# Gram products in quarters of 32 channels, with rearranged waits and a mixing bias on TensorE

**Trace summary.** The page is one execution under the profiler, slowest core; times in us unless marked ns, Lnnn a source line. Parts: engine busy times, 40 slices in busy tenths (PEclk is TensorE's granted clock), DMA queues, the critical chain, the costliest instruction groups (busy, mean ns, idle before and its releaser), DMA issues.

```text
span 295.7 us, 11267 instructions
## 1 busy us (share of the span) xinstructions
PE 253.6 (86%) x4908; PEld 176.6 (60%) x4908; DVE 204.4 (69%) x420; ACT 173.8 (59%) x318; POOL 87.2 (29%) x92
## 2 busy tenths in 40 slices
PE   3399999998978948797679899999799879998991
PEld 1179766677744737675568788877677733233331
DVE  0597509788882698977995756676668787497661
ACT  0545688758383632783547567766787557655541
POOL 9573743322111312121724853323122000000000
PEclk9869999999995997997889999999999999999998
DMA  8999980000000000000000000000000000010102
GB/s 178 332 334 334 321 182 3 0 3 4 0 2 0 3 4 2 3 4 2 3 2 4 4 2 6 4 6 2 4 2 4 2 2 4 0 28 2 28 2 57
DMA packets 16704, 13.94 MB, mean 47 GB/s; under 512 B 4112, under 2 KB 16400, under 8 KB 16528
## 3 DMA queue, kind: packets, MB, share of 16 engines
q1 hardware_dynamic: 10128, 7.87, 9.8%
q10 hardware_dynamic: 6528, 5.36, 6.5%
HBM read 12.39 MB, written 0.84 MB: 45 GB/s over the span
## 4 chain that ended last, share of the span: by engine, by line
PE 63%; DVE 23%; issue 4%; ACT 4%; DMA 2%; POOL 1%; ACTq 1%; DVEq 0%
PE banks L1200 13%; PE banks L1448 9%; PE banks L1432 6%; PE banks L1461 4%; PE banks L1478 4%; PE banks L1267 3%; PE banks L1246 3%; DVE pixels L947 3%; PE banks L1565 2%; DVE pixels L943 2%; PE banks L1581 2%; PE banks L1621 2%; DMA pixels<-in_x_dram 2%; PE banks L1234 1%; DVE pixels L933 1%
## 5 line engine op out<-in xcount | busy, mean ns | idle before, releaser
L313 POOL TENSOR_TENSOR qbd<-q,weights 128x448 f32<-128x448 f32 x32 | 32.2, 1012 | 77.5 <-PE banks L1432 77.2
L1448 PE MATMUL banks<-pixels,convw 64*64 64x204 f32 x768 | 43.6, 355 | 10.4 <-DVE pixels L947 10.4
L1200 PE MATMUL banks<-pixels,weights 128*64 128x204 f32 x416 | 39.2, 349 | 5.3 <-ACT pixels L449 5.3
L1200 PEld LDWEIGHTS banks<-pixels,weights 128*64 128x64 f32 x416 | 32.3, 142 | 12.9 <-issue 8.1
L252 DVE COPY pixels<-pixels 64x1368 f32<-64x1368 f32 x16 | 29.8, 1862 | 13.9 <-DMA pixels<-in_x_dram 13.6
L1448 PEld LDWEIGHTS banks<-pixels,convw 64*64 64x64 f32 x768 | 30.8, 139 | 14.0 <-issue 11.8
L943 DVE TENSOR_REDUCE pixels<-banks 128x8 f32<-128x408 f32 x32 | 18.6, 581 | 24.3 <-PE banks L1448 23.1
L1432 PE MATMUL banks<-kbd,qbd 64*64 64x102 f32 x1024 | 30.9, 258 | 1.6 <-ACT pixels L574 0.9
L588 ACT ACTIVATE pixels<-banks 115x512 f32<-115x512 f32 x32 | 19.1, 597 | 18.6 <-PE banks L1461 18.5
L252 POOL COPY pixels<-pixels 64x1368 f32<-64x1368 f32 x8 | 24.2, 3028 | 17.9 <-DMA pixels<-in_x_dram 9.4
L1432 PEld LDWEIGHTS banks<-kbd,qbd 64*64 64x64 f32 x1024 | 24.7, 135 | 6.4 <-issue 4.8
(11 more groups left out here) (202 smaller groups left out, 461.2 us busy)
## 6 DMA issues: line engine op xcount, KB each, us to landing
pixels<-in_x_dram ACTq DMA_DIRECT2D x24, 218.0 KB, 10.2
pixels<-in_x_dram SPq DMA_DIRECT2D x24, 218.0 KB, 11.1
weights<-in_w_dram SPq DMA_DIRECT2D x1, 1200.0 KB, 14.1
out_dram<-pixels SPq DMA_DIRECT2D x8, 102.0 KB
weights<-in_w_dram SPq DMA_DIRECT2D x1, 432.0 KB, 4.1
```

The lines of the kernel that those rows point to most:

```text
L313: pool.tensor_tensor(qbd[u][:, :].rearrange("p (c h i) -> p c h i", c=QB, h=H), qv.unsqueeze(2).to_broadcast([128, QB, H, NI]), w("headmas ...
L1200: last = nc.tensor.matmul(bank[g % 2][64 * half:64 * half + 64, (e % 2) * SN:(e % 2 + 1) * SN], w("tok")[:, v * C:(v + 1) * C], src, start ...
L1448: last = nc.tensor.matmul(bank[2 + r][64 * to:64 * to + 64, 0:4 * N], convw[64 * r:64 * r + 64, k * HI:(k + 1) * HI], src[64 * r:64 * r + ...
```

**Old kernel.**

- measured time, median of 2 runs: 306.46 us (305.97 to 306.95)
- profiled execution, its own time: 297.51 us
- its span: 295.7 us
- TensorE matmul, busy: 253.6 us, 86%
- VectorE, busy: 204.4 us, 69%
- ScalarE, busy: 173.8 us, 59%
- GpSimd, busy: 87.2 us, 29%
- chain that ended last, by engine: PE 63%; DVE 23%; issue 4%; ACT 4%; DMA 2%
- embedding done, first Gram products: until about 68 us
- second masks and sums of Gram products: 104.4 to 111.3 us
- pipeline of pairs: 106 to about 243 us

**Task.**

```python
qkv = (x @ w_qkv.T + b_qkv).reshape(b, n, 3, h, hd).transpose(2, 0, 3, 1, 4)
q, k, v = (qkv[0], qkv[1], qkv[2])
qgr, _ = jnp.linalg.qr(q)
kgr, _ = jnp.linalg.qr(k)
attn_grass = jnp.einsum('bhnd,bhmd->bhnm', qgr, kgr) ** 2 * grassman_scale
dots = jnp.einsum('bhnd,bhmd->bhnm', q, k)
attn_eucl = dots * scale
attn_riem = dots ** 2 * riem_scale
a = jnp.concatenate([attn_eucl, attn_riem, attn_grass], axis=1)
inv = (bn_gamma * jax.lax.rsqrt(bn_var + BN_EPS))[:, None, None]
a = (a - bn_mean[:, None, None]) * inv + bn_beta[:, None, None]
a = jnp.einsum('oc,bcnm->bonm', conv_w, a) + conv_b[None, :, None, None]
a = jax.nn.softmax(a, axis=-1)
out = jnp.einsum('bhnm,bhmd->bhnd', a, v)
```

**Change tried.** Six things change together:

- The Gram products are made as 32x32 quarters (four of them for each 128 rows instead of two of 64x64), so that a Gram tile is 128x128 instead of 128x256, and masks and sums run over 4 heads instead of 8. The mask is a new `own_head`. The masks and sums of the second half are one pair of instructions over 1024 columns instead of two pairs.
- The value products of groups 2 and 3 (`group_values`) move from pipeline steps 1 and 3 into the front, to banks 2 and 3.
- ScalarE evicts the first tokens of the second half before it loads its logarithm table.
- The selection `select_q_and_k(0)` stands ahead of the tokens BT+4.
- GpSimd's block queries of pairs 3 to 11 also wait until VectorE has done the factorisation parts that stand ahead of a given row maximum.
- For the first 13 pairs TensorE adds the mixing bias by 4 more matmul calls (a diagonal matrix times ones), and VectorE leaves out one small instruction in each row maximum and subtracts with a plain TENSOR_TENSOR.

```diff
--- before.py
+++ after.py
@@ -47,6 +47,7 @@
 WROWS = 64 + EW * 2
 TILES_AT = (6, 8, 12, 12)
 VW = 3 * D
+QH, QC = H // 2, C // 2
 
 
 
@@ -58,6 +59,26 @@
 ROUTE_ALL = ROUTE_RANKED + 8
 TINY = 2.0 ** -126
 
+
+
+FACTOR_PARTS = {1: ((), (2,)), 2: ((3,), (4,)), 3: ((5,), (6,)), 4: ((), (7,)),
+                5: ((8,), ()), 6: ((9,), (10,)), 7: ((11,), (12,)), 8: ((13,), (14,)), 9: ((15,), ())}
+ELIMINATE, SCALE, SIGNS = 4, 2, 5
+
+
+def parts_before_max(s):
+
+    parts = [i for t in range(1, s + 1) for i in FACTOR_PARTS.get(t, ((), ()))[0]]
+    parts += [i for t in range(1, s) for i in FACTOR_PARTS.get(t, ((), ()))[1]]
+    i = min(max(parts + [1]), 2 * D - 2)
+    if i < D - 1:
+        return "elim", (D - 1) * ELIMINATE + SCALE + (i + 1) * ELIMINATE
+    if i == D - 1:
+        return "elim", 2 * ((D - 1) * ELIMINATE + SCALE)
+    return "lu", (D - 1) * SIGNS + 2 + (i - D + 1) * SIGNS
+
+
+BIASED = 13
 
 
 def _columns():
@@ -118,7 +139,8 @@
         turned = sb("turned", [128, 128])
         sq = sb("square", [128, 2 * GN])
         rstd = sb("rstd", [128, 2 * GN])
-        convw = sb("convw", [2 * HI, 3 * HI])
+        convw = sb("convw", [2 * HI, 4 * HI])
+        bias_ones = sb("bias_ones", [2 * HI, 4 * N])
         mixc = sb("mixc", [2 * HI, 16])
         qbd = [sb(f"qbd{u}", [128, QB * HI]) for u in range(2)]
         pr = [sb(f"probs{u}", [128, NC4 * 128]) for u in range(2)]
@@ -152,9 +174,10 @@
 
 
         qk_tok = [part(0, 4 * 128) for _ in range(2)]
-        gmask = [part(0, 4 * C) for _ in range(2)]
+        gmask = [part(0, 4 * QC) for _ in range(2)]
+        own_head = part(0, QH)
         cgram = part(0, D * 32)
-        grams = part(0, BT * 4 * C)
+        grams = part(0, BT * 4 * QC)
         atop = part(0, D * 32)
         aug = part(0, 4 * D * 3 * D)
         etmp = part(0, 4 * D * 2 * D)
@@ -189,9 +212,9 @@
         S = {n: ctx.enter_context(nc.semaphore(n)) for n in """
             w_embed w_rest pix0_0 pix1_0 pix0_1 pix1_1 pix0_2 pix1_2 pix0_3 pix1_3 pix0_4 pix1_4 pix0_5 pix1_5 pix0_6 pix1_6 pix0_7 pix1_7 even0 odd0 even1 odd1 raw_pads embed gelu_done prep sqv
             fold_mm folded sq_done cen_mm var_mm ln_done std_done xn_done
-            zero_wr2 zero_vbd zero_bdm pads
+            bias_ones zero_wr2 zero_vbd zero_bdm pads
             q_mm k_mm q_done k_done kbd_k tok_tr v_mm qk_tok_done v_tok_done
-            gram_mm gmask_done cgram_done gram_cp atop_cp atop_mm g_mm aug_done elim pivots pivot_ln roots_done lu linv_done sel_mm
+            gram_mm gmask_done cgram_done own_head gram_cp atop_cp atop_mm g_mm aug_done elim pivots pivot_ln roots_done lu linv_done sel_mm
             mstep z_mm ik_cp sel_cp z_cp bd_done kp_mm kp_done cvec_mm cvec
             qbd_ready dots sq3 mix rmax_s rmaxc_s sub_s exp_s tr_s pt_s av_s raw_s rsum_s o_done turned folded_mm folded_wp
             proj_mm h_attn sq2_done cen2_mm var2_mm ln2_done std2_done xn2_done
@@ -273,6 +296,7 @@
         @block.gpsimd
         def _(pool):
             pool.memset(pixels_sb[0][:, :].rearrange("p (a c) -> p a c", c=PER * SW)[:, :, XW:], 0.0).then_inc(S["raw_pads"], 1)
+            pool.memset(bias_ones[:, :], 1.0).then_inc(S["bias_ones"], 1)
             pool.memset(wr2[:, :], 0.0).then_inc(S["zero_wr2"], 1)
             pool.memset(VBD[:, :], 0.0).then_inc(S["zero_vbd"], 1)
             for u in range(2):
@@ -309,6 +333,8 @@
 
                 if wait:
                     pool.wait_ge(S["dots"], s - 1)
+                if 3 <= s < 12:
+                    pool.wait_ge(S[parts_before_max(s - 2)[0]], parts_before_max(s - 2)[1])
                 qv = q_sb[:, ds(s * N, QB * NI)].rearrange("p (c i) -> p c i", i=NI)
                 pool.tensor_tensor(qbd[u][:, :].rearrange("p (c h i) -> p c h i", c=QB, h=H),
                                    qv.unsqueeze(2).to_broadcast([128, QB, H, NI]),
@@ -478,15 +504,15 @@
 
             def gram_copy(t):
                 act.wait_ge(S["gram_mm"], t + 1)
-                c = 4 * C * (t % BT)
-                nc.scalar.activation(grams[:, c:c + 4 * C], bank[6 + t % 2][:, 0:4 * C], ACT.Copy).then_inc(S["gram_cp"], 1)
+                c = 4 * QC * (t % BT)
+                nc.scalar.activation(grams[:, c:c + 4 * QC], bank[6 + t % 2][:, 0:4 * QC], ACT.Copy).then_inc(S["gram_cp"], 1)
 
             def group_values(g):
                 act.wait_ge(S["v_mm"], g + 1)
                 for half in range(2):
                     r = slice(64 * half, 64 * half + N)
                     nc.scalar.activation(vbd[r, g * GP * H // 2:(g + 1) * GP * H // 2, 0:3:2, half, :],
-                                         bank[(2 if g < 2 else 6) + g % 2][r, 0:GP * C].rearrange("p (c x d) -> p c x d", x=2, d=D),
+                                         bank[2 + g % 2][r, 0:GP * C].rearrange("p (c x d) -> p c x d", x=2, d=D),
                                          ACT.Copy).then_inc(S["v_tok_done"], 1)
 
             def pivot_roots(b):
@@ -546,20 +572,22 @@
             gelu(3)
             q_and_k(2)
             squares_ln(3, 2)
+            tokens(BT)
             logarithms()
             std_ln(3, 4)
-            tokens(BT)
             tokens(BT + 1)
             gram_copy(BT)
             for t in range(BT + 2, BT + 4):
                 tokens(t)
                 gram_copy(t - 1)
+            group_values(2)
             q_and_k(3)
             for t in range(BT + 4, T2):
                 tokens(t)
                 gram_copy(t - 1)
             gram_copy(T2 - 1)
             fold_projection()
+            group_values(3)
             grass_keys(0)
 
             def squares(s, u, wait):
@@ -659,10 +687,7 @@
 
             for s in range(6):
                 step(s, s % 2)
-                if s == 2:
-                    group_values(2)
-                elif s == 4:
-                    group_values(3)
+                if s == 4:
                     pivot_roots(1)
             steady(step, 6, 11)
             act.wait_ge(S["sel_mm"], 2)
@@ -769,11 +794,11 @@
             def gram_block(t):
 
                 dve.wait_ge(S["gram_mm"], t + 1)
-                gm = gmask[t % 2][:, :].rearrange("p (a h d) -> p a h d", a=4, h=H)
+                gm = gmask[t % 2][:, :].rearrange("p (a h d) -> p a h d", a=4, h=QH)
                 if t >= 2:
                     dve.wait_ge(S["cgram_done"], t - 1)
-                nc.vector.tensor_tensor(gm, bank[6 + t % 2][:, 0:4 * C].rearrange("p (a h d) -> p a h d", a=4, d=D),
-                                        w("headmask").unsqueeze(1).unsqueeze(3).to_broadcast([128, 4, H, D]),
+                nc.vector.tensor_tensor(gm, bank[6 + t % 2][:, 0:4 * QC].rearrange("p (a h d) -> p a h d", a=4, d=D),
+                                        own_head.unsqueeze(1).unsqueeze(3).to_broadcast([128, 4, QH, D]),
                                         ALU.mult).then_inc(S["gmask_done"], 1)
                 dve.wait_ge(S["gmask_done"], t + 1)
                 nc.vector.tensor_reduce(cgram.rearrange("p (d a) -> p a d", d=D)[:, 4 * t:4 * t + 4, :],
@@ -908,8 +933,12 @@
             dve.wait_ge(S["cvec_mm"], 1)
             link(nc.vector.tensor_tensor(mixc[0:HI, 15:16], bank[5][0:HI, 508:509], vec("conv_b", HI), ALU.add), "cvec")
             link(nc.vector.tensor_copy(mixc[HI:2 * HI, 15:16], mixc[0:HI, 15:16]), "cvec")
+            link(nc.vector.tensor_scalar(convw[:, 3 * HI:4 * HI], w("eye64"), mixc[:, 15:16], None, ALU.mult), "cvec")
             tokens_free(dve)
+            heads = w("headmask")
+            nc.vector.tensor_tensor(own_head, heads[:, 0:QH], heads[:, QH:H], ALU.add).then_inc(S["own_head"], 1)
             qr_eye()
+            dve.wait_ge(S["own_head"], 1)
             for t in range(BT):
                 gram_block(t)
             qr_load(0)
@@ -923,14 +952,12 @@
             block_m(0)
             qr_eye()
             dve.wait_ge(S["gram_cp"], BT)
-            sums = cgram.rearrange("p (d a) -> p a d", d=D)
-            for k in range(2):
-                a = slice(k * 2 * BT, (k + 1) * 2 * BT)
-                masked = grams.rearrange("p (a h d) -> p a h d", h=H, d=D)[:, a]
-                nc.vector.tensor_tensor(masked, masked, w("headmask").unsqueeze(1).unsqueeze(3).to_broadcast([128, 2 * BT, H, D]),
-                                        ALU.mult).then_inc(S["gmask_done"], 1)
-                dve.wait_ge(S["gmask_done"], BT + 1 + k)
-                nc.vector.tensor_reduce(sums[:, a, :], masked.rearrange("p a h d -> p a d h"), AX, ALU.add).then_inc(S["cgram_done"], 1)
+            masked = grams.rearrange("p (a h d) -> p a h d", h=QH, d=D)
+            nc.vector.tensor_tensor(masked, masked, own_head.unsqueeze(1).unsqueeze(3).to_broadcast([128, 4 * BT, QH, D]),
+                                    ALU.mult).then_inc(S["gmask_done"], 1)
+            dve.wait_ge(S["gmask_done"], BT + 1)
+            nc.vector.tensor_reduce(cgram.rearrange("p (d a) -> p a d", d=D), masked.rearrange("p a h d -> p a d h"),
```

(53 more changed lines are left out.)

**After the run.** The kernel now needs 5.1% less time.

The changed kernel takes 285.19 us (median of 11 runs, 283.84 to 288.5) against 305.01 us (median of 10 runs, 299.64 to 306.95): a ratio of 0.9485, 95% interval 0.9437 to 0.9533. Executions of the kernel before spread by 7 us and the ratio goes by the faster of them, so it is milder than that of the two medians (0.935). The forecast was 296 us, with a range of 291.5 to 300.5.

The account below looks back on a forecast made before the run. The path was taken to run through TensorE and VectorE, alternating in pipeline steps 1 to 9, with TensorE full from about 155 us. 306.5 us less 8 (front) and 2.5 (pipeline) gave 296 us, range 291.5 to 300.5.

Parts of the forecast that it names:

- a little more: Front, TensorE after its wait for token evictions: extra gain beyond about 2 us if the half clock there goes too; unsized.
- the sum: Whole kernel: 306.5 us less 8 us for the front and 2.5 us for the pipeline gives 296 us.
- Front, forecast 8 us: Ahead of the first row maximum: smaller Gram tiles, filled eviction wait and shorter second masks and sums save about 8 us.
- sums of one Gram tile: Front, VectorE: with half the elements, one tile's sum falls from 0.62 us to about 0.4 us.
- the second masks and sums: Front, VectorE: 2.8 and 4.0 us, all on the chain; half the elements save 3.4 us.
- Values moved into the front: Two value blocks of 1.1 us leave TensorE's pipeline, about 1 us on the path; in the front they fill a wait.
- Early token eviction: Front: first eviction ahead of the table load, with values in TensorE's 1.9 us wait, gives back about 2 us.
- Pipeline, bias and waits of the block queries: Pipeline: about 4 us won where VectorE sets the pace, against 2 to 3 us of added TensorE matmul records.
- the bias: First 13 pairs: VectorE loses about 0.28 us a pair; TensorE's 8 more records cost 0.43 us per pair, 2 to 3 us.
- the waits put on GpSimd: Pipeline: block queries beside row maxima spare small VectorE instructions delays; priced with the bias at about 4 us together.
- The rival: Pipeline: block queries delay dots in nine pairs by 0.7 us, bias paid in full, 12 us together; 312.5 us; slower 0.03.

**Why the direction was right and the size wrong.**

The kernel got faster, as forecast, but by far more: 285.2 us against a forecast of 296 us and a lower bound of 291.5 us. ("Pipeline" is the part in which the pairs of images pass, "front" all ahead of the first row maximum; half clock is a granted TensorE clock of 0.50.)

**Main cause of the measured outcome.** The changed front brings most, the changed pipeline the rest. With the two pipeline changes undone and the front as changed the kernel took 291.4 us, between 303.7 us for the kernel before and 286.0 us for the changed one, on one chip: 12.3 us for the front with the values moved into it, 5.4 us for the pipeline. The 12.3 us are loose, as executions of before on that chip ran from 296.7 to 306.9 us. Against the one of them at a clock of 0.960 (296.7 us) the front brings about 6 us; by this comparison the rest is what most executions of before lose at a clock of 0.91 to 0.92, and the kernel with only the front changed (0.944 to 0.963) does not. So the gain of the front is less work and fewer stretches at half clock; which edit ends the half clock was not found. A trace of before at its ordinary time (span 303.8 us, mean clock 0.923) has TensorE at a granted clock of 0.50, that is 1.2 GHz, from 91 to 106 us while it is busy for 14.05 of 15 us; the changed kernel in that stretch has 1.00 in one trace and 0.89 in the other. Time at half clock, an estimate from the mean clocks as twice the missing share of the span, is 47 us in that trace of before, 27 us in its first trace, and 17 to 19 us in the two of the changed kernel.

**Step that failed first: the trace was taken for the usual execution.** The forecast put the half clock at "a little more" and gave it no term, and the sum subtracted differences read from a trace of 297.5 us at a clock of 0.955 from a measured 306.5 us. The 9 us between the two was shown beside the prediction and was not asked about. Most executions of before take 302 to 306 us at a clock of 0.91 to 0.92, and the change removes part of just these losses. Between the first traces of before and after the gain is 12.9 us, close to the 10.5 us of the sum; between the second traces it is 18.9 us. Of the 8.1 us by which the second trace of before is the longer, 4.7 us lie ahead of the first row maximum and 2.6 us in the 12 pairs behind it.

**Front, forecast 8 us.** Up to the first row maximum the first pair of traces gives 5.6 us and the second 10.0 us. The single terms: sums of one Gram tile 622 to 378 ns, as forecast; the second masks and sums 6.8 to 3.2 us, forecast 3.4 us of gain, as forecast. But with Gram products of 64 channels put back alone the kernel took 288.2 us, only 2.2 to 3.0 us more than the changed one, and the quarter tiles bring 3.6 us of TensorE waits in which no other engine is awaited (four of 4.2 us together in the trace, against one of 0.6 us with 64 channels). The forecast had no such term. The half clock of ordinary executions made up for it: the front passes its 8 us only in the second pair of traces (10.0 us against 5.6), by a term that the forecast did not have.

**Values moved into the front, forecast as a gain (about 1 us in the pipeline, and a filled wait in the front).** No gain came, and by the medians the sign was wrong: with them left in the pipeline the kernel took 284.1 us, against 285.2 and 286.0 us, with overlapping executions. The first row maximum then comes 3 us earlier, while the 12 pairs behind it take only 0.5 us longer. The wait in the front was filled as forecast (TensorE's wait for a token eviction is 1.36 us with the values in the pipeline and 0.33 us with them in the front), but the two products take 2.2 us for the 1.0 us of wait that they fill, and in the pipeline they are nearly free. In the front they also shift the place at which TensorE stops with no other engine awaited: in the changed kernel's traces 1.4 and 1.6 us inside the Gram rows, for which VectorE then waits before the second factorisation; with the values in the pipeline 1.0 us among the mixing records, where VectorE has work. By these traces 1.4 to 2.4 of the 3 us arise there; the rest is there before the second masks, and was not taken apart.

**Early token eviction, forecast with the filled wait as about 2 us.** TensorE's wait of 1.58 us for it went, to 0.33 us in the changed kernel, but not by the eviction alone: with the eviction early and the value products left in the pipeline a wait of 1.36 us stood one tile later. With the eviction late as well the wait was 1.58 us again, the clock was 0.50 from about 87 to 93.9 us, and the span grew by 2.4 us. The measured medians differ by 0.9 us only (284.9 and 284.1 us, on two chips), so its price in time is between 0 and 2.4 us. The page "TensorE: Matmul & The Clock Gate" of the Trainium skill, section "Part 1: The HAM clock gate (the "warmup" mystery)", says that the array's clock is gated to 1.2 GHz by how busy it has lately been; the fall after this wait agrees with it, and the 15 us at 0.50 in which TensorE was busy for 14.05 us do not. The wait of 1.58 us was followed by half clock from 88 to 94.8 us in the first trace of before and from about 90 to 110 us in the second, and the wait of 1.36 us by none: what decides between them no run here shows.

**Pipeline, bias and waits of the block queries: forecast about 1.5 us net (4 us won, 2 to 3 us paid); measured 5.4 us.** Two terms were mis-sized. (The forecast's 2.5 us had one more for the values, judged above.)

First, the bias. The forecast gave 0.28 us a pair to VectorE and let TensorE pay 2 to 3 us. With the bias back on VectorE the kernel took 290.4 us. With the bias on VectorE and TensorE's extra records kept as filler it took 291.3 us. So the shorter row maximum is worth 5.3 us over 13 pairs, 0.41 us each, and the extra records cost about 0.9 us in all, not 2 to 3 (a difference between two chips, and not measured in the changed kernel itself). Part of the 0.41 us is the other change's doing: with the bias on VectorE and the block queries held back to the row maximum, the small addition took 0.47 to 0.53 us in five of the 13 pairs, beside a block query, and 0.23 us alone. Read from the traces, a row maximum from its start to the end of the subtraction took 1.53 us and now takes 1.20 us, and the small instruction that went was one of those that stretched beside GpSimd: 0.89 us in the first trace of before, 0.97 us in the second. The latter:

```profile
150.51 0.97 DVE L945 TENSOR_SCALAR pixels<-pixels,mixc 128x8 f32<-128x8 f32 x1
...
152.49 0.98 POOL L313 TENSOR_TENSOR qbd<-q,weights 128x448 f32<-128x448 f32 x1
152.68 0.84 DVE L841 TENSOR_TENSOR pixels<-pixels 128x36 f32<-128x36 f32 x1
```

(the first stood beside a memset of GpSimd from 149.58 to 151.4 us, the second beside a block query; 0.23 and 0.20 us are their times alone.)

Second, the waits put on GpSimd. With them taken away the kernel took 289.4 us, 3.4 us more: three instructions of 8 to 32 elements took 0.84 to 1.00 us again and ended with GpSimd's. The forecast named the mechanism and priced it with the shorter row maximum at 4 us together, before TensorE's cost. The page "SBUF — State Buffer" of the Trainium skill, section "Who interferes with whom", says that a VectorE instruction with two SBUF inputs contends with a GpSimd instruction that reads SBUF, that one in a two-port mode contends with GpSimd, and that a reduce on this chip never does. The traces agree for the block queries: two-input instructions of 8 and 12 elements took 1.00 and 0.84 us beside them, and the maximum kept its 0.58 us, as did the subtraction, which has one input in PSUM.

The two are partly one gain: 4.4 us and 3.4 us alone (from 286.0 us, on another chip), 5.4 us together.

**The rival.** The prediction's strongest way to a slower kernel, block queries that come late for the dots, did not happen: in the traces of the changed kernel no wait of the dots for GpSimd appears among TensorE's waits.

**What stays open.** The front's 12.3 us do not come apart into its parts: the quarter tiles taken back alone cost 2.2 to 3.0 us, the values taken back alone win 1 to 2 us by the medians, and taking back the eviction as well costs 0.9 us (2.4 us by trace). Undone one by one they leave the stretch from 90 to 98 us at full clock in the first two cases, so they can stand in for each other; whether the earlier selection, which was never undone, or only the sum of them, keeps ordinary executions out of the 15 us at half clock was not tried.

**What to carry to other kernels.**

Where the measured median and the profiled execution of the kernel before differ by some per cent, compare their granted clocks before summing anything, and take a second trace: the loss that the trace lacks may be what the change removes (here 297.5 us at 0.955 against 305.7 us at 0.923). Small VectorE instructions on SBUF operands should not stand beside long GpSimd ones (8 to 32 elements took 0.84 to 1.00 us here, 0.17 to 0.20 us alone); a PSUM reduction is a free place for those. Work moved out of a VectorE-paced loop into the front may be paid there, and shifts what comes behind it; here the move of the values brought nothing, and cost 1 to 2 us by the medians.

**What the runs showed of the hardware that was not expected.**

- The same program runs at a mean granted clock of 0.912 to 0.960 from one execution to the next, and its time goes along: 305.27 us at 0.919 and 296.68 us at 0.960.
- TensorE stayed at 1.2 GHz through 15 us in which it was busy for 94% of the time (14.05 of 15 us, granted clock 0.50).
- A higher mean clock did not bring a shorter time: with filler records it was about 0.970 against 0.958 without, and the kernel took 291.3 us and 290.4 us (on two chips, and the filler has a cost of its own).
- Doubling the matmul records of a stretch brought TensorE waits of 1.2 and 1.6 us (up to 1.9 us in other runs) for which the profile names no other engine. The instruction queue moved 42 packets against 39 (40 with Gram products of 64 channels); that the waits are for instructions was not shown.
